# A decoder on eight cores: the order of work at the end of the first cross attention, the place of one load, and the number of warm-up matmuls

## Chip, cores and metric

One Trainium2 chip (trn2), eight cores. Each core runs the same program on its own share of the rows; no core waits for another. The metric is the device time of the slowest core, in microseconds.

## The reference

Two batches of 512 rows of width 128 pass through six sublayers. Each is followed by adding the input and a layer norm over the 128 columns:

```python
x = _layernorm(x + _L0_attn_ref(x, ...))     # 16 heads, 16 keys per row from the sequence
x = _layernorm(x + _L0_xattn_ref(x, ctx))    # 16 heads of 64, 77 context rows, masked
x = _layernorm(x + _L0_ffn_ref(x, ...))      # shared + top 2 of 8 experts, GELU, 512 wide
x = _layernorm(x + _L1_attn_ref(x, ...))     # recurrent state per head (delta rule)
x = _layernorm(x + _L1_xattn_ref(x, ctx))    # 16 heads of 8, 77 context rows
x = _layernorm(x + _L1_ffn_ref(x, ...))      # shared + top 2 of 8 experts, SiLU, 352 wide
```

where `_layernorm` is `(x - mean) / sqrt(var + 1e-5)`.

## The kernel before, in words

**Tiles.** A core owns one tile of 128 rows (`OT` = 3, the last of its four) and works on the `HT` = 4 tiles up to it, in the layout 128 rows on the partitions. Everything is written by hand: one instruction stream per engine, and semaphores between them. The streams below are in program order, and each engine takes its own strictly in that order.

**Loads** are all issued by SyncE, in the order of the list `LOADS` (line 263): `x`, `x_oth`, `ident`, `wa`, `cols`, `head8`, and further ones. `ident` (the identity used for transposes) and `cols` (nine columns of gains and biases, 4.5 KB) share one semaphore (`TOGETHER`, line 290), so `need(pe, "ident")` waits for both. Behind the list come nine staged weight sets `cw` of the first feed-forward; the last nine loads, the sets `fw` of the second feed-forward (line 422), wait for splits of `cw` or `fw` sets that free their stage.

**Start.** TensorE runs `W[0]` = 17 matmuls on zeros (line 1486; `W` is at line 61), waits for `ident` and transposes the four normalized tiles z (line 1492). ScalarE copies them with gain and bias from `cols`; then come the matmuls with `wa` (line 1498) and, by the same line 1492, transposes of the differences between z and its neighbours, `a_zo`, which VectorE makes half by half (lines 1051 to 1054) from `x_oth`.

**First cross attention** (VectorE from line 1112). It goes over `UNITS` = 8 half tiles in 11 steps `i`; `u = i - 3` is the unit whose probabilities are transposed, `t = u // 2` its tile. In a step VectorE copies transposed probabilities out of PSUM when `u` is odd (line 1118), reduces the maxima and sums of other units, and splits a weight set (`split_c`: the low half of an f16 pair, line 1095). It adds a tile's result from PSUM to `pre` (`b_add`, line 1098) when `u` is even and takes its statistics (line 1145) when `u` is odd. In step 8 it also splits set 5 (line 1139).

**Norm of the first three tiles.** Behind the loop stand the means (line 1147), the variances plus epsilon (line 1148), GpSimd's root (line 441, `pow` with -0.5, in the order of `v_ready`), and `apply` (line 917), which writes `res` and counts up `z_ready`. Then the fourth tile: `b_add(OT)`, statistics, variance, root with `low_x` of the first three tiles beside it (line 1160), `apply`. TensorE transposes three tiles at once and the fourth behind it (line 1663), with warm-up matmuls between, and starts the feed-forward (line 1687). VectorE adds a bias row (line 1165) and waits in `gap` (line 994) for the router's logits.

**ScalarE** waits at line 658 for split 5 before the first GELU, because its output overlies the stages of `cw` sets 0 to 3. **GpSimd** clears `d_L` (line 464) behind the root of the second attention's keys; at that time VectorE writes z for the second attention (`turned_set`, line 1228), which ScalarE takes at line 531 behind its weight sets 4 to 6 (lines 543 and 550).

Of the kernel before, what the change touches and what calls it, by code (L numbers as in the profile page):

```python
# [11 lines left out]
ALU = mybir.AluOpType  # L12
# [12 lines left out]
HT = S // P  # L25
OT = HT - 1
# [6 lines left out]
UNITS = 2 * HT  # L33
# [24 lines left out]
KB = GH * GK + GH  # L58


W = (17, 2, 4, 5, 3, 18, 4, 1, 19, 3, 3, 12, 8, 3, 17, 3, 0, 5, 2, 0, 3, 2, 4, 2, 2, 6)


XS, WS, HS = 2.0 ** 10, 2.0 ** 6, 2.0 ** 4
# [29 lines left out]
def program(nc, a):  # L94
    ctx = ExitStack()
    with ctx:
# [11 lines left out]
        cols = sb("cols", [P, len(COLS)])  # L108
# [34 lines left out]
        res = sb("res", [P, HT, D])  # L143
        pre = sb("pre", [P, HT, D])
        bn6 = sb("bn6", [P, B * HT, 6])
        bn2 = sb("bn2", [P, B * HT, 2])
        rt = sb("rt", [P, 3, 64])
# [110 lines left out]
        def s(name):  # L258
            if name not in sems:
                sems[name] = sem(name)  # L260
            return sems[name]

        LOADS = [("x", res[:, :, :], a["x"].rearrange("(t p) d -> p t d", p=P)),
                 ("x_oth", a_oth, a["x_oth"].rearrange("(t p) d -> p t d", p=P)),
                 ("ident", ident[:, :], a["ident"]),
                 ("wa", wa[:, :, :], a["wa"]),
                 ("cols", cols[:, :], a["cols"]),
                 ("head8", tabs[:, 0:P], a["tabs"][:, 0:P]),
                 ("ctxT", ctxT[:, :], a["ctxT"]),
                 ("wxkv", wxkv, a["wxkv"]),  # L270
# [28 lines left out]
        def need(eng, *names):  # L299
            for n in names:  # L300
                if n in LATER_NAMES:

                    eng.wait_ge(s("in_later"), 16 * len(LATER))
                elif n in BEHIND_NAMES:
                    eng.wait_ge(s("in_behind"), 16 * len(BEHIND))
                else:
                    eng.wait_ge(loaded(n), 16 * len(TOGETHER.get(n, (n,))))


        X, F, G, EX, H = range(5)  # L310
# [30 lines left out]
        IN_B = 6  # L341
# [7 lines left out]
        def c_done(eng, e):  # L349

            eng.wait_ge(s("c_split"), e + 1)
# [77 lines left out]
        def _(pool):  # L429
# [7 lines left out]
            def root(n, v, y, rows=P):  # L437

                pool.wait_ge(s("v_ready"), roots[0] + 1)
                roots[0] += 1  # L440
                nc.gpsimd.tensor_tensor(y, v, minus_half[0:rows, 0:1].to_broadcast([rows, n]), ALU.pow).then_inc(  # L441
                    s("v_root"), 1)
# [18 lines left out]
            pool.wait_ge(s("d_zero"), 1)  # L461
            nc.gpsimd.memset(inv_x[:, 0:HB * CH:CH + 1], 1.0).then_inc(s("d_zero"), 1)
            root(HT, rt[:, 0, HT:2 * HT], rt[:, 2, HT:2 * HT])
            nc.gpsimd.memset(d_L, 0.0)
            nc.gpsimd.memset(e_kT[:, EP:EK * P], 0.0).then_inc(s("d_zero"), 1)

# [55 lines left out]
        def _(act):  # L522
# [132 lines left out]
            nc.scalar.activation(xT[:, P * OT:S], ps[:, OWN_BANK, 0:P], ACT.Copy).then_inc(s("xT_ready"), 1)  # L655
            need(act, "fb1")

            c_done(act, IN_B - 1)
            for g in range(NE):
                if g >= 2:  # L660

# [186 lines left out]
        def _(dve):  # L848
            done = [0]

            def link(ins, between=None):

                done[0] += 1
                ins.then_inc(s("dve_chain"), 1)
                at = done[0]
                if between:
                    between()
                dve.wait_ge(s("dve_chain"), at)
# [17 lines left out]
            def root(y, ins, between=None):  # L876

                ins.then_inc(s("v_ready"), 1)
                roots[0] += 1
                at = roots[0]  # L880
                if between:
                    between()
                dve.wait_ge(s("v_root"), at)
                return y
# [19 lines left out]
            def stats(src, t0, t1, at=0):  # L904

                for t in range(t0, t1):
                    ins = nc.vector.bn_stats(bn6[:, at + t, :], src[:, t, :])
                return ins

            def means(t0, t1):  # L910
                for t in range(t0, t1):
                    ins = nc.vector.bn_aggr(bn2[:, t, :], bn6[:, t, :])
                link(ins)

            def apply(src, dst, y, t0=0, t1=HT, at=0, tell=False):
                for t in range(t0, t1):
                    ins = nc.vector.tensor_scalar(dst[:, t, :], src[:, t, :], bn2[:, at + t, 0:1], y[:, t - t0:t - t0 + 1],
                                                  ALU.subtract, ALU.mult)
                    if tell:
                        ins.then_inc(s("z_ready"), 1)  # L920
                return ins
# [170 lines left out]
            def split_c(e):  # L1092

                c_high_done(dve, e)
                nc.vector.scalar_tensor_tensor(cw[:, 1, e, :], c_stage[e], WS, cw[:, 0, e, :], ALU.mult,  # L1095
                                               ALU.subtract).then_inc(s("c_split"), 1)
# [16 lines left out]
            for i in range(NI):  # L1113
                u = i - LAG
                t = u // 2
                if u >= 0 and u % 2 == 1:
                    dve.wait_ge(s("b_turn_ps"), 3 * t + 2)
                    nc.vector.tensor_copy(b_pT[:, 4:8, :], ps[:, 5, :].rearrange("p (c n) -> p c n", n=P)).then_inc(  # L1118
                        s("b_pT_dve"), 1)
                if i < UNITS:  # L1120
                    dve.wait_ge(s("b_sc"), i + 1)
                    nc.vector.tensor_reduce(per_head(i, B_MAX).rearrange("p (b j) -> p b j", b=2), score_ps(i), AX.X,  # L1122
                                            ALU.max, negate=True).then_inc(s("b_max"), 1)
                if i in TAKEN:
                    take_max(i)
                if i in BESIDE:
                    split_c(BESIDE[i])
                if 1 <= i <= UNITS:
                    dve.wait_ge(s("b_exp"), i)
                    link(nc.vector.tensor_reduce(per_head(i - 1, B_SUM), unit(i - 1), AX.X, ALU.add))  # L1130
                    nc.vector.reciprocal(per_head(i - 1, B_RS), per_head(i - 1, B_SUM)).then_inc(s("b_rs"), 1)  # L1131
                if i == UNITS:

                    dve.wait_ge(s("b_rs"), UNITS)
                    q = slice(UH // 2, UH)
                    nc.vector.tensor_tensor(unit(UNITS - 1)[:, q, :], unit(UNITS - 1)[:, q, :],
                                            per_head(UNITS - 1, B_RS)[:, q].unsqueeze(2).to_broadcast([P, UH // 2, CTX]),
                                            ALU.mult).then_inc(s("b_prob_dve"), 1)
                    split_c(IN_B - 1)
                if u >= 2 and u % 2 == 0:  # L1140
                    b_add(t - 1)
                if u >= 2 and u % 2 == 1:

                    dve.wait_ge(s("b_yadd"), t)
                    ins = stats(pre, t - 1, t)
            link(ins)
            means(0, OT)
            apply(pre, res, root(rt[:, 2, 0:OT], nc.vector.tensor_scalar(rt[:, 0, 0:OT], bn2[:, 0:OT, 1], EPS, None,
                                                                         ALU.add)), 0, OT, tell=True)
            b_add(OT)  # L1150
            dve.wait_ge(s("b_yadd"), HT)
            link(stats(pre, OT, HT))
# [20 lines left out]
                return ins  # L1173


            need(dve, "tabs")
            gap(6)

# [999 lines left out]
```

## Time and profile before

| what | us |
|---|---|
| three runs, median (lowest, highest) | 194.12 (193.9, 194.84) |
| the profiled execution, its own time | 194.11 |
| its span, slowest core (core 3) | 192.3 |
| spans of all cores | 189.6 to 192.3 |
| busy on core 3: TensorE, VectorE, ScalarE, GpSimd | 175.8, 142.6, 130.8, 53.8 |

The span runs from the first to the last instruction of a core; the execution's time has what lies around it too. All times within the span are counted from its start. In a row of the timeline the first number is the start, the second the duration of the whole group, "xN" the number of instructions merged in it, and the bracket gives the idle time of the engine before it and what ended that. PE is TensorE, PEld its weight loads, DVE VectorE, ACT ScalarE, POOL GpSimd, SPq SyncE's queue. PEclk is the granted TensorE clock, 1.00 being 2.4 GHz.

### The profile page before, as it was taken

The page shows a single profiled execution, that of the slowest core. Times are in us where ns is not written, and L with a number is a line of the kernel's source. Part 1 is how long each engine was busy: PE and PEld are TensorE (multiplying, and loading weights), DVE is VectorE, ACT ScalarE, POOL GpSimd, SP SyncE. Part 2 cuts the span into 40 slices and gives each one's busy share as a digit, 9 for nine tenths or more (in the row PEclk, how much of TensorE's full clock was granted, in tenths as well). Part 3 has the DMA queues.
Part 4 walks back from the last instruction along what each step waited for, and adds up shares of the span by engine and source line. Part 5 has one row for each costly group of instructions (what it writes and reads, how often), then busy time and mean ns, then how long its engine had stood idle before and what let it go on. Part 6 is the DMA issues. An engine that isn't in the chain of part 4 may idle for free.

```text
span 192.3 us, 5393 instructions; the slowest of 8 cores (189.6 to 192.3 us)
## 1 busy us (share of the span) xinstructions
PE 175.8 (91%) x2194; PEld 129.2 (67%) x2194; DVE 142.6 (74%) x404; ACT 130.8 (68%) x280; POOL 53.8 (28%) x54
## 2 busy tenths in 40 slices
PE   7499999899897999999999998999999998899890
PEld 2268978687584577667777864675987544559790
DVE  2917989979896598999999998899422455448973
ACT  3054887996952999998999998676445863415550
POOL 6400002342422000000051003320899435023461
PEclk9969999999999999999999999999999999999999
DMA  4799999800412001204029410000000000000000
GB/s 129 185 266 397 288 272 336 199 14 0 123 31 95 0 0 28 100 3 123 3 53 354 143 68 0 3 5 0 3 7 3 3 0 3 0 0 3 2 5 15
DMA packets 7377, 15.69 MB, mean 82 GB/s; under 512 B 1955, under 2 KB 4235, under 8 KB 7256
## 3 DMA queue, kind: packets, MB, share of 16 engines
q1 hardware_dynamic: 7352, 15.35, 26.0%
q8 instruction: 17, 0.28, 0.6%
q14 instruction: 8, 0.07, 0.1%
HBM read 15.28 MB, written 0.07 MB: 80 GB/s over the span
## 4 chain that ended last, share of the span: by engine, by line
PE 54%; DVE 24%; ACT 9%; issue 4%; DMA 3%; POOL 3%; SPq 1%; POOLq 0%; DVEq 0%; ACTq 0%
PE ps L1687 11%; PE ps L1698 10%; PE ps L1814 5%; PE ps L1481 4%; DMA cols<-in_cols 3%; DVE cwf L1095 3%; PE ps L1498 3%; PE ps L1585 2%; PE ps L1636 2%; DVE sm L1122 2%; DVE sm L1130 2%; ACT arena L550 2%; DVE hid L1343 2%; PE ps L1891 2%; PE ps L2066 2%
## 5 line engine op out<-in xcount | busy, mean ns | idle before, releaser
L1481 PE MATMUL ps<-warm 128*128 128x512 f16 (+1 forms) x135 | 33.5, 388 | 1.2 <-DVE warm L1036 1.2
L441 POOL TENSOR_TENSOR rt<-rt,minus_half 128x1 f32<-128x1 f32 (+3 forms) x12 | 11.0, 914 | 71.1 <-DVE rt L1198 37.3
L1698 PEld LDWEIGHTS ps<-cwf,arena 128*128 128x128 f16 x432 | 24.8, 98 | 1.9
L1698 PE MATMUL ps<-cwf,arena 128*128 128x128 f16 x432 | 25.4, 219 | 0.0
L668 ACT ACTIVATE hid<-ps,fb 128x512 f32<-128x512 f32 x36 | 24.0, 690 | 1.9 <-PE ps L1687 1.7
L1182 DVE SCALAR_TENSOR_TENSOR arena<-hid,arena 128x512 f16<-128x512 f32 x36 | 23.2, 686 | 2.9 <-ACT arena L673 2.9
L1687 PE MATMUL ps<-arena,cwf 128*128 128x512 f16 x108 | 24.8, 379 | 0.0
L1481 PEld LDWEIGHTS ps<-warm 128*128 128x128 f16 x135 | 13.2, 102 | 13.8 <-issue 1.9
L673 ACT ACTIVATE arena<-hid 128x512 f16<-128x512 f32 x36 | 21.8, 637 | 0.0
L447 POOL TENSOR_TENSOR arena<-arena,sm 128x616 f32<-128x616 f32 (+1 forms) x8 | 9.5, 1188 | 37.2 <-DVE sm L1131 37.2
L1687 PEld LDWEIGHTS ps<-arena,cwf 128*128 128x128 f16 x108 | 10.3, 98 | 11.2 <-ACT arena L651 0.2
L503 POOL TENSOR_TENSOR arena<-arena 128x1152 f16<-128x1152 f32 x5 | 11.8, 2378 | 3.0 <-ACT arena L550 3.0
L2066 PE MATMUL ps<-hid,arena 128*128 128x128 f16 x162 | 10.5, 219 | 0.9 <-DVE hid L1449 0.9
L1172 DVE SCALAR_TENSOR_TENSOR pre<-ps,comb,pre 128x128 f32<-128x128 f32 x36 | 10.6, 343 | 0.4 <-PE ps L2080 0.2
L1636 PE MATMUL ps<-arena 128*128 128x128 f32 (+1 forms) x80 | 10.3, 277 | 0.4 <-DVE arena L1118 0.4
L1585 PE MATMUL ps<-arena,xT 128*128 128x308 f32 x32 | 10.6, 421 | 0.0
L1636 PEld LDWEIGHTS ps<-arena 128*128 128x128 f32 (+1 forms) x80 | 9.7, 191 | 1.3 <-DVE arena L1118 1.0
L2066 PEld LDWEIGHTS ps<-hid,arena 128*128 128x128 f16 x162 | 9.4, 98 | 1.5 <-DVE hid L1449 1.2
L543 ACT ACTIVATE arena<-arena 128x1152 f16<-128x1152 f32 x9 | 10.4, 1156 | 0.0
L1388 DVE TENSOR_TENSOR arena<-ps,arena 128x64 f32<-128x64 f32 x14 | 3.2, 225 | 8.8 <-PE ps L1891 8.8
L517 POOL TENSOR_TENSOR hid<-hid 128x384 f16<-128x384 f32 x8 | 7.2, 914 | 8.9 <-ACT hid L830 8.9
L623 ACT ACTIVATE arena<-ps,sm 128x77 f32<-128x77 f32 x40 | 9.3, 368 | 0.5 <-DVE sm L1122 0.5
(296 smaller groups left out, 363.4 us busy)
## 6 DMA issues: line engine op xcount, KB each, us to landing
arena<-in_fw SPq DMA_DIRECT2D x9, 576.0 KB, 3.8
arena<-in_cw SPq DMA_DIRECT2D x5, 512.0 KB, 19.4
hid<-in_cw SPq DMA_DIRECT2D x4, 512.0 KB, 10.4
wx<-in_wxkv SPq DMA_DIRECT2D x1, 768.0 KB, 9.2
tabs<-in_tabs SPq DMA_DIRECT2D x1, 764.0 KB, 18.7
wx<-in_wxq SPq DMA_DIRECT2D x1, 512.0 KB, 10.0
wx<-in_wxo SPq DMA_DIRECT2D x1, 512.0 KB, 9.4
rows<-in_rows SPq DMA_DIRECT2D x1, 452.0 KB, 16.1
```

The source lines that it names most:

```text
L441: nc.gpsimd.tensor_tensor(y, v, minus_half[0:rows, 0:1].to_broadcast([rows, n]), ALU.pow).then_inc(s("v_root"), 1)
L503: nc.gpsimd.tensor_tensor(fw[:, 1, e, :], f_stage[:, e % FSLOTS, :], fw[:, 0, e, :], ALU.subtract).then_inc(s("f_split_pool"), 1)
L668: nc.scalar.activation(hid[:, g % 2, c, :], ps[:, c, :], ACT.Gelu_apprx_tanh, bias=fb1[:, g, c:c + 1], scale=1.0 / (XS * WS)).then_inc(s(" ...
L673: nc.scalar.activation(hp[:, g % 2, 0, c - 1, :], hid[:, g % 2, c - 1, :], ACT.Copy, scale=HS).then_inc(s("c_high"), 1)
L1172: ins = nc.vector.scalar_tensor_tensor(pre[:, t, :], y, by, pre[:, t, :], ALU.mult, ALU.add)
L1182: nc.vector.scalar_tensor_tensor(hp[:, g % 2, 1, c, :], hid[:, g % 2, c, :], HS, hp[:, g % 2, 0, c, :], ALU.mult, ALU.subtract).then_inc(s ...
L1481: mm(ps[:, bank, at:at + w], warm[:, 0:128], warm[:, 0:w], start=start, stop=True, skip_group_check=not start)
L1585: ins = mm(ps[:, bank, 0:UC * CTX], xT[:, 128 * t:128 * t + 128], b_z[:, o:o + UC * CTX], start=False, stop=True, skip_group_check=True)
L1636: ins = mm(ps[:, Y_BANK[t], 0:128], b_pT[0:w, k, :], b_vo[0:w, k, :], start=(k == 0), stop=(k == XK - 1))
L1687: ins = mm(ps[:, c, :], cw[:, p, g, 128 * c:128 * c + 128], xs[:, q, :], start=(i == 0), stop=(i == 2))
L1698: ins = mm(out, hp[:, g % 2, p, c, 128 * t:128 * t + 128], cw[:, q, g, F0 + D * c:F0 + D * c + D], start=(first and i == 0), stop=(c == C0 ...
L2066: ins = mm(ps[:, 2 + 2 * (g % 2) + up, P * c:P * c + P], fw[:, p, g, o:o + P], f_xs[:, q, :], start=(i == 0 and c == 0), stop=(i == 2), sk ...
```

## The change

The load of `cols` moves ahead of `wa`. The warm-up matmuls at the start go from 17 to 21. In the first cross attention the third tile's statistics, the means of three tiles and their variances move from the loop's last step and from behind the loop into step 9 (`u == UNITS - 2`), behind `b_add(2)` and ahead of the last copy; the wait for the root stays behind the loop. The split of set 5 moves from step 8 to behind the norm and the bias row, ahead of `gap(6)`. ScalarE's wait is for split 3 in place of split 5. GpSimd waits for the four tiles of z ahead of clearing `d_L`.

```diff
-W = (17, 2, 4, 5, 3, 18, 4, 1, 19, 3, 3, 12, 8, 3, 17, 3, 0, 5, 2, 0, 3, 2, 4, 2, 2, 6)
+W = (21, 2, 4, 5, 3, 18, 4, 1, 19, 3, 3, 12, 8, 3, 17, 3, 0, 5, 2, 0, 3, 2, 4, 2, 2, 6)
...
                  ("ident", ident[:, :], a["ident"]),
+                 ("cols", cols[:, :], a["cols"]),
                  ("wa", wa[:, :, :], a["wa"]),
-                 ("cols", cols[:, :], a["cols"]),
...
             root(HT, rt[:, 0, HT:2 * HT], rt[:, 2, HT:2 * HT])
+            pool.wait_ge(s("z_ready"), TILES_BEFORE[G] + HT)
             nc.gpsimd.memset(d_L, 0.0)
...
-            c_done(act, IN_B - 1)
+            c_done(act, 3)
...
-                    split_c(IN_B - 1)
                 if u >= 2 and u % 2 == 0:
                     b_add(t - 1)
-                if u >= 2 and u % 2 == 1:
+                if u == UNITS - 2:
+
+                    dve.wait_ge(s("b_yadd"), OT)
+                    link(stats(pre, OT - 1, OT))
+                    means(0, OT)
+                    nc.vector.tensor_scalar(rt[:, 0, 0:OT], bn2[:, 0:OT, 1], EPS, None, ALU.add).then_inc(
+                        s("v_ready"), 1)
+                    roots[0] += 1
+                if u >= 2 and u % 2 == 1 and t < OT:
 
                     dve.wait_ge(s("b_yadd"), t)
-                    ins = stats(pre, t - 1, t)
-            link(ins)
-            means(0, OT)
-            apply(pre, res, root(rt[:, 2, 0:OT], nc.vector.tensor_scalar(rt[:, 0, 0:OT], bn2[:, 0:OT, 1], EPS, None,
-                                                                         ALU.add)), 0, OT, tell=True)
+                    stats(pre, t - 1, t)
+            dve.wait_ge(s("v_root"), roots[0])
+            apply(pre, res, rt[:, 2, 0:OT], 0, OT, tell=True)
             b_add(OT)
...
+            split_c(IN_B - 1)
             need(dve, "tabs")
             gap(6)
```

## Rows read from the trace of the kernel before

**Rows 1.** Spans and mean granted clock of four of the eight cores.

```profile
core 0: 190.6 us, clock 0.997
...
core 2: 190.8 us, clock 0.998
core 3: 192.3 us, clock 0.990
...
core 6: 190.5 us, clock 0.998
```

**Rows 2.** Core 3: a load with its time to landing, then the timeline to 11 us.

```profile
cols<-in_cols SPq DMA_DIRECT2D x1, 4.5 KB, 6.2
...
1.19 5.21 PE L1481 MATMUL ps<-warm 128*128 128x512 f16 x17 [1.19 <-DVE warm L1036]
...
9.04 0.66 PE L1492 MATMUL ps<-ident,z 128*128 128x128 f32 x4 [2.65 <-DMA cols<-in_cols]
...
9.82 0.43 DVE L1053 TENSOR_TENSOR arena<-z,arena 128x256 f32<-128x256 f32 x1
...
10.29 0.69 PE L1498 MATMUL ps<-xT,wa 128*128 128x256 f32 x2 [0.16 <-ACT xT L563]
```

**Rows 3.** Timeline of the start: three rows of core 0, two of core 6.

```profile
8.96 0.66 PE L1492 MATMUL ps<-ident,z 128*128 128x128 f32 x4 [1.98 <-DMA cols<-in_cols]
...
10.39 0.43 DVE L1053 TENSOR_TENSOR arena<-z,arena 128x256 f32<-128x256 f32 x1
...
11.37 0.38 PE L1492 MATMUL ps<-ident,arena 128*128 128x128 f32 x2
...
8.34 0.66 PE L1492 MATMUL ps<-ident,z 128*128 128x128 f32 x4 [1.16 <-DMA cols<-in_cols]
...
10.28 0.42 DVE L1053 TENSOR_TENSOR arena<-z,arena 128x256 f32<-128x256 f32 x1
```

**Rows 4.** Core 3 by windows: busy PE, PEld, DVE, ACT, POOL; PEclk, DMA, GB/s.

```profile
12.00:14.50 2.50, 2.50 (x9) 1.79 (x8) 0.01 (x1) 0.90 (x2) 0.00 (x0) 0.55 1.07 309
```

**Rows 5.** Core 3, timeline of the end of the first cross attention.

```profile
52.96 1.50 PE L1636 MATMUL ps<-arena 128*128 128x128 f32 x12
...
54.14 1.72 DVE L1095 SCALAR_TENSOR_TENSOR cwf<-arena,cwf 128x1024 f16<-128x1024 f32 x1
...
55.86 2.65 PE L1636 MATMUL ps<-arena 128*128 128x128 f32 x20
...
56.18 0.68 DVE L1118 COPY arena<-ps 128x512 f32<-128x512 f32 x1
...
56.78 0.28 DVE L907 BATCH_NORM_STATS2 bn<-pre 128x6 f32<-128x128 f32 x1
56.91 1.41 PEld L1636 LDWEIGHTS ps<-arena 128*128 128x128 f32 x12 [0.18 <-DVE arena L1118]
...
57.69 0.85 POOL L441 TENSOR_TENSOR rt<-rt,minus_half 128x3 f32<-128x3 f32 x1 [2.91 <-DVE rt L1148]
...
58.57 0.86 DVE L917 TENSOR_SCALAR res<-pre,bn,rt 128x128 f32<-128x128 f32 x3 [0.96 <-POOL rt L441]
...
59.35 0.28 DVE L1100 TENSOR_TENSOR pre<-ps,pre 128x128 f32<-128x128 f32 x1
```

**Rows 6.** Core 3 by windows, the first feed-forward; columns as above.

```profile
63.00:110.00 47.00, 47.00 (x515) 34.21 (x513) 41.87 (x98) 45.06 (x79) 3.34 (x3) 1.00 0.25 79
```

**Rows 7.** Core 3, timeline: VectorE at the router's logits.

```profile
64.63 0.19 DVE L994 TENSOR_TENSOR sm<-ps,rows 128x32 f32<-128x32 f32 x1 [1.63 <-PE ps L1656]
```

**Rows 8.** Core 3, timeline ahead of and in the second attention's start.

```profile
115.92 0.95 POOL L464 MEMSET hid<- 128x1024 f32 x1
116.08 1.52 DVE L917 TENSOR_SCALAR z<-pre,bn,rt 128x128 f32<-128x128 f32 x4
...
117.18 1.16 ACT L550 ACTIVATE arena<-arena 128x1152 f32<-128x1152 f32 x1
...
120.30 0.42 DVE L1274 TENSOR_TENSOR arena<-arena 128x256 f32<-128x256 f32 x1 [0.24 <-ACT arena L699]
```

## The prediction

> **What bounds the kernel now.** I read the cores first, since the time is that of the slowest. Core 3 takes 192.3 us, core 2 190.8, core 0 190.6, core 6 190.5 [rows 1]; the page's head gives 189.6 for the fastest. Core 3 alone has a mean clock of 0.990. So what only core 3 gains counts down to the next core; below that, all eight must move.
>
> Second, the start of core 3 [rows 2]. TensorE's 17 warm-up matmuls run from 1.19 to 6.40. The first transposes start at 9.04, after 2.65 us of idleness that the load of `cols` ends: `ident` and `cols` share one semaphore, and `cols` stands in the queue behind the 256 KB of `wa`. Issued at 2.78 and landed 6.2 us later, it comes at 9.0. What is to be transposed has been there for long, as VectorE is by then at differences made from it. In core 0 the same transposes start at 8.96 after 1.98 us of idleness, in core 6 at 8.34 after 1.16 [rows 3].
>
> Third, the clock by windows. From 12.0 to 14.5 core 3 is granted 0.55 [rows 4]: it stands mostly at 1.2 GHz, not 2.4, and TensorE is busy the whole time (2.50 of 2.50). It had been idle for 2.65 us before; core 0, idle for 1.98, has a mean clock of 0.997 over the whole span. The price: the two spans are 1.7 apart, the starts 0.08, so 1.6 us.
>
> Fourth, the timeline of the end of the first cross attention [rows 5]. VectorE does the split of weight set 5 (54.14, 1.72 us), then the copy that TensorE awaits (56.18), then the third tile's statistics (56.78); GpSimd's root follows (57.69 to 58.54) and three normalizations (58.57 to 59.43). Only behind these stands the addition of the fourth tile, at 59.35, although its matmuls end at 55.86 + 2.65 = 58.51. From that addition on, norm, transpose and conversion are one chain up to the feed-forward, where TensorE has no gap: from 63 to 110 it is busy 47.00 us of 47 at clock 1.00 [rows 6]. What is gained ahead of it goes through.
>
> **The change, part by part.** The sum is made against the profiled execution: a span of 192.3 us and 194.11 in all, so 1.81 lie around the span. The median of the runs shown, 194.12, is the same to 0.01.
>
> *`cols` ahead of `wa`.* Every load takes one place in the queue, and `cols` is issued 0.47 earlier, at 2.31. If it lands earlier by that alone, it comes at 8.5 in core 3; this is the upper end, as it also passes 256 KB. The lower end is set elsewhere. The transposes of the second half of the differences follow the first ones by 11.37 - 8.96 = 2.41 us in core 0, and they need VectorE's second subtraction, which the change doesn't touch: it ends at 10.39 + 0.43 = 10.82 there, at 10.70 in core 6 and at 10.25 in core 3 [rows 2, 3]. A start before 10.82 - 2.41 = 8.41 in core 0, 8.29 in core 6 or 7.84 in core 3 brings nothing more. Gains: 0.55 in core 0, 0.05 in core 6, and in core 3 from 0.5 to 1.2; I take 0.7, nearer to the row of `cols` itself. `wa` moves to where `cols` is, 9.0; its first matmul stands 10.29 - 9.04 = 1.25 us behind the start, so at 9.6 for a start at 8.35, and has 0.6 to spare. Were the start 7.84, it would be at 9.1 and still just in time. The loads behind keep their places.
>
> *Four more warm-ups.* The 17 take 0.31 us each on average, at two rates that differ by two; so four more take between 0.6 and 1.2. TensorE is free at 7.0 to 7.6 in core 3 and at the latest at 6.98 + 1.2 = 8.2 in core 0, before the starts reckoned above: no cost. Idleness left in core 3: at most 8.5 - 7.0 = 1.5 us, less than the 1.98 that did core 0 no harm. I take it that the fall goes: 1.6 us in core 3, nothing elsewhere. This is the least certain term; its ends are 0 and 1.6.
>
> *Third sum and root ahead of the copy.* The third tile's matmuls end at 52.96 + 1.50 = 54.46 [rows 5]. With the split gone VectorE is free by then. Addition at 54.5, statistics 0.3 later, and from statistics to root 57.69 - 56.78 = 0.91 as now: the root runs from 55.7 to 56.6. The copy comes behind the variances, at about 55.7, where it now starts at 56.18. TensorE's weight load waited 0.18 us for it, so the fourth tile's matmuls end at 58.33. Three normalizations (0.86) from 56.6 end at 57.5, before that. The fourth addition then starts 0.1 behind its matmuls, at 58.45 for 59.35: 0.9 us, on every core alike. The bounds: no more than 59.35 - 58.33 = 1.0; and nothing, if the three transposes and the low part that VectorE computes before the last norm turn out to be the longer way. I take 0.9, because those transposes also stand right behind the matmuls and move as far. GpSimd is asked for the same roots in the same order, nothing is queued behind them that someone awaits, and the link from the second tile's statistics to the means is only shifted.
>
> *The last split behind the norm.* It now stands ahead of the router's logits, for which VectorE waits 1.63 us until 64.63 [rows 7]. That wait is its cover: beside GpSimd's products it took 1.72, here GpSimd is idle. Without the cover it would cost its whole length, with it at most 0.1; I take 0. ScalarE's wait is changed to split 3, as its output overlies stages 0 to 3 only. SyncE issues the second `fw` load behind this split, so later by as much, and everything behind it in that queue waits for later splits anyway; ScalarE reads it three groups on.
>
> *GpSimd waits for z before it clears `d_L`.* Today the clearing starts at 115.92 and the normalizations at 116.08; four take 1.52 us, where three alone took 0.86, so 0.4 is lost [rows 5, 8]. I take 0 for its return: ScalarE, which must take the turned z, is at its own weights until 117.18 + 1.16 = 118.34, and z is complete at 117.60 even now. The clearing then meets the second normalization, which feeds a later stage; VectorE waits 0.24 us behind it. The Trainium skill (SBUF — State Buffer, section SBUF: two separate sides) says that GpSimd and a VectorE operation in a two-port mode shut each other out for a whole instruction. By that rule alone the sum would be 0.4 lower if z were the limit, and the trace's 1.52 us agrees with the shutting out.
>
> **The sum.** Core 3: 192.3 - 1.6 - 0.7 - 0.9 = 189.1. Core 0: 190.6 - 0.55 - 0.9 = 189.15; core 2 starts and ends like it, 189.35. Core 6: 190.5 - 0.05 - 0.9 = 189.55, now the slowest. With 1.81: 191.4 us, 2.7 less, or 1.4%. Some 0.5% (1 us) is what a measurement of this kernel can tell from no change.
>
> **The rivals.**
> *A core still falls to the low clock.* It gains the start and the norm alone: 192.3 - 0.7 - 0.9 + 1.81 = 192.5. For it: all eight cores must hold, at landings that differ from core to core. Against it: at most 1.5 us of idleness where 1.98 did no harm. The Trainium skill (TensorE: Matmul & The Clock Gate, section The HAM clock gate) says that the gate follows recent activity on a clock of its own, which the kernel's start doesn't reset; by that the same gap can spare one core and hit another. 0.15.
> *The norm's gain is swallowed.* The low part or the copy is late, and 0.9 becomes 0.2: core 6 gives 190.25 + 1.81 = 192.1. Against it: the copy has 0.5 us to spare. 0.09.
> *Both together:* 192.3 - 0.5 - 0.2 + 1.81 = 193.4, which can't be told from no change. 0.09.
> *Slower.* With the gaps ahead of it changed, the clock of a core falls in the solid stretch of the feed-forward. t us at half rate cost t/2 there, since nothing is idle. It decides above 7.4 us, where 3.7 eat the 2.7 gained and 1 more; 8 us give 191.4 + 4 = 195.4. Against it: that stretch is granted 1.00. 0.05.
> *The forecast:* 0.62.
>
> **How the numbers follow.** Faster: 0.62 + 0.15 + 0.09 = 0.86; same 0.09; slower 0.05. The range reaches down to 190.4, where core 6 would be no later than core 3 at the best end of its start: 192.3 - 1.6 - 1.2 - 0.9 + 1.81. It reaches up to 193.2, past the first two rivals.
>
> **What would show it.** The root of the first three tiles ended before the last copy's matmuls, and the fourth addition about 0.1 behind the last L1636; the first transposes at 7.8 to 8.5 on all cores, with under 1.5 us of idleness before them; a clock of 1.00 from 9.6 to 14.5; L994 still waiting, if only for a moment. A slowest core near 190.8 with a low clock in its start would be the first rival; a fourth addition on time and a last transpose that isn't, the second. A slowest core whose clock is low after 60 would prove the forecast wrong altogether.

## The result and the profile after

The changed kernel takes 193.76 us, the median of 20 runs (192.5 to 196.18); the kernel before, run beside it 20 times, 194.75 us. The ratio is 0.9954, with an interval of 0.9935 to 0.9974: 1.0 us less, where 2.7 were forecast. The interval leaves out 1, and the gain is just under the 0.5% named ahead as what a measurement can tell. The 194.75 is also 0.6 above the 194.12 of the three runs that the forecast started from. Ratios and medians of spans leave out a slower state, which either kernel falls into now and then and in which the cores of one die (0 to 3 or 4 to 7) take some per cent longer at a lower clock. The profiled execution took 193.58 us, with a span of 191.8 on its slowest core.

The cores first; these rows answer to [rows 1].

```profile
core 0: 191.7 us, clock 0.974
core 1: 190.9 us, clock 0.981
core 2: 191.1 us, clock 0.983
core 3: 190.2 us, clock 0.981
core 4: 189.8 us, clock 0.987
core 5: 190.9 us, clock 0.988
core 6: 191.8 us, clock 0.978
core 7: 189.8 us, clock 0.989
```

Core 3 went from 192.3 to 190.2, as was wanted. But cores 0 and 6 went up, to 191.7 and 191.8, and no core has a mean clock over 0.989, where before only one was below 0.997. So three stretches have to be looked at: the start, the end of the cross attention, and wherever the clock is low.

The start of core 0 (its rows of before are [rows 3]): a load with its time to landing, and then the timeline.

```profile
cols<-in_cols SPq DMA_DIRECT2D x1, 4.5 KB, 4.2
```

```profile
1.19 7.39 PE L1488 MATMUL ps<-warm 128*128 128x512 f16 x21 [1.19 <-DVE warm L1037]
...
2.31 0.43 SPq L407 DMA_DIRECT2D cols<-in_cols  x1
...
6.51 1.11 DVE L918 TENSOR_SCALAR z<-res,bn,rt 128x128 f32<-128x128 f32 x4
...
8.42 0.60 PE L1499 MATMUL ps<-ident,z 128*128 128x128 f32 x4
```

`cols` is there at 2.31 + 4.2 = 6.5, and z at 6.51 + 1.11 = 7.62. The transposes start at 8.42 and wait for neither: the row has no idle time, since TensorE is still at its 21 warm-ups, until 1.19 + 7.39 = 8.58 by the modelled ends. They are 0.5 us earlier than before.

The end of the first cross attention, by the timeline of core 0. It answers to [rows 5].

```profile
53.13 0.17 DVE L1147 TENSOR_SCALAR rt<-bn 128x3 f32<-128x3 f32 x1
53.21 0.68 DVE L1119 COPY arena<-ps 128x512 f32<-128x512 f32 x1
...
53.38 0.85 POOL L441 TENSOR_TENSOR rt<-rt,minus_half 128x3 f32<-128x3 f32 x1 [0.96 <-DVE rt L1147]
...
53.49 2.40 PE L1643 MATMUL ps<-arena 128*128 128x128 f32 x20
...
54.26 0.86 DVE L918 TENSOR_SCALAR res<-pre,bn,rt 128x128 f32<-128x128 f32 x3 [0.37 <-POOL rt L441]
...
55.93 0.29 DVE L1101 TENSOR_TENSOR pre<-ps,pre 128x128 f32<-128x128 f32 x1 [0.81 <-PE ps L1643]
...
59.62 1.22 DVE L1096 SCALAR_TENSOR_TENSOR cwf<-arena,cwf 128x1024 f16<-128x1024 f32 x1
...
61.19 0.19 DVE L995 TENSOR_TENSOR sm<-ps,rows 128x32 f32<-128x32 f32 x1 [0.35 <-PE ps L1663]
```

The root is done at 54.23, the normalizations at 55.12, and the fourth addition starts 0.04 us behind the last matmul (53.49 + 2.40 = 55.89), which VectorE now waits for. The split of set 5 takes 1.22 us in place of 1.72 and ends before the logits; L995 still waits 0.35 where it waited 1.63 [rows 7].

Then the clock, by windows of core 0, of core 4 from the next die, and the last two of core 6. The columns are those of [rows 4].

```profile
60.00:98.00 38.00, 38.00 (x400) 27.17 (x399) 34.59 (x85) 36.52 (x64) 3.11 (x2) 1.00 0.24 70
99.00:114.00 15.00, 15.00 (x163) 11.50 (x161) 12.86 (x38) 13.85 (x21) 0.85 (x1) 0.82 0.41 127
126.00:127.00 1.00, 1.00 (x7) 0.66 (x6) 0.96 (x3) 0.61 (x3) 0.00 (x0) 0.57 0.00 0
127.00:128.00 1.00, 1.00 (x4) 0.45 (x3) 0.93 (x4) 1.00 (x6) 0.00 (x0) 0.50 0.00 0
...
100.00:101.00 1.00, 1.00 (x19) 1.00 (x17) 0.60 (x2) 1.00 (x3) 0.00 (x0) 0.81 1.13 262
105.00:106.00 1.00, 1.00 (x22) 1.00 (x20) 1.00 (x2) 1.00 (x3) 0.00 (x0) 1.00 0.64 69
...
147.00:148.00 1.00, 0.07 (x8) 0.02 (x4) 0.19 (x1) 0.97 (x2) 0.00 (x0) 0.98 0.00 0
148.00:149.00 1.00, 1.00 (x36) 0.83 (x36) 0.22 (x1) 1.00 (x2) 0.16 (x1) 0.50 0.00 0
```

Two things stand here that the profile of before has nowhere. In the solid feed-forward, cores 0 to 3 are granted 0.81 from 98 or 99 to 114 or 115, and cores 4 to 7 from 99 or 100 to 105 or 106. That is neither 1.2 nor 2.4 GHz. Behind it, core 0 falls to 1.2 GHz (0.50) at 126 and core 6 at 148, the latter right after a microsecond in which TensorE was busy for 0.07.

A third thing is smaller. On six of the eight cores TensorE stops once, between 147 and 149, for 0.38 to 0.93 us inside a run of small matmuls, and the profile shows nothing that it waits for ("issue"); before, no core has a stop over 0.33 us of this kind in that stage. Core 6, the longest:

```profile
147.98 0.43 PE L1885 MATMUL ps<-arena,wx 32*32 32x64 f32 x8 [0.93 <-issue]
```

Cut into stages, the two profiled executions compare so (us; the times are starts of first matmuls):

| stage | before | after |
|---|---|---|
| start to projection (L1522, now L1529) | 14.6 to 15.5, core 3 17.3 | 14.4 to 15.2 |
| projection to first feed-forward matmul | 44.9 to 45.0 | 43.9 (core 7 44.4) |
| feed-forward to L1750, now L1757 | 56.8 | 58.1 on cores 0 to 3, 57.1 to 57.4 on 4 to 7 |
| from there to L1996, now L2003 | 40.2 to 40.6 | 40.2 to 41.3, core 0 41.7, core 6 43.3 |
| rest | 33.1 to 33.2 | 33.1 to 33.4 |

For core 6 that is -0.6 for the start, -1.0 for the norm, +0.3 for the feed-forward and +2.6 for the stage behind it, 1.3 in all: 190.5 to 191.8. What the change was made for is there on every core, and on the slowest core something else took more than that away. Whether that something is the change's doing is the question.

### The profile page after: what moved, and what is told of

It is laid out like the page before. It is cut to its first block, busy times and chain, and to the rows that moved or that the text cites. A ratio compares the mean times of both kernels' runs of the same rounds, so it can differ in the third digit from the quotient of the medians.

```text
span 191.8 us, 5402 instructions; the slowest of 8 cores (189.8 to 191.8 us)
## 1 busy us (share of the span) xinstructions
PE 177.1 (92%) x2198; PEld 129.3 (67%) x2198; DVE 141.9 (74%) x404; ACT 130.7 (68%) x280; POOL 54.0 (28%) x54
## 4 chain that ended last, share of the span: by engine, by line
PE 56%; DVE 24%; ACT 9%; issue 5%; POOL 3%; DMA 2%; POOLq 0%; DVEq 0%; ACTq 0%
PE ps L1694 11%; PE ps L1705 10%; PE ps L1821 5%; PE ps L1488 5%; PE ps L1643 3%; DVE cwf L1096 3%; DVE sm L1123 2%; ACT arena L551 2%; DVE hid L1350 2%; PE ps L1505 2%; POOL rt L441 2%; PE ps L2073 2%; ACT arena L544 2%; DMA res<-in_x 2%; PE ps L1898 2%
## 5 line engine op out<-in xcount | busy, mean ns | idle before, releaser
L1488 PE MATMUL ps<-warm 128*128 128x512 f16 (+1 forms) x139 | 35.1, 394 | 1.2 <-DVE warm L1037 1.2
L1694 PE MATMUL ps<-arena,cwf 128*128 128x512 f16 x108 | 25.4, 385 | 0.0
L1488 PEld LDWEIGHTS ps<-warm 128*128 128x128 f16 x139 | 13.7, 103 | 14.8 <-issue 2.8
```

Of the source, the lines that this page charges most:

```text
L1488: mm(ps[:, bank, at:at + w], warm[:, 0:128], warm[:, 0:w], start=start, stop=True, skip_group_check=not start)
L1694: ins = mm(ps[:, c, :], cw[:, p, g, 128 * c:128 * c + 128], xs[:, q, :], start=(i == 0), stop=(i == 2))
```

## The experiments

Two theories. **A:** the new code brings on the changes of clock, with its warm-ups or by moving the work that follows. **B:** they come and go from one execution to the next in either kernel; the 1.6 us of core 3 were such an accident, and the change is worth what it does on every core, about 1.3 us. Three groups, each on one chip with runs of the kernel before beside it; the chips differ.

### First group: both kernels again, and two parts

`c_before` is the kernel before, unchanged, and `c_after` the changed one.

> The kernel before, unchanged, once more, to see the clock of all its runs. In the changed kernel's trace all eight cores are granted 0.81 from about 99 to 105 (cores 4 to 7) or to 114 us (cores 0 to 3). Theory A, the change brings this level about: no stretch at 0.81 here, mean clocks of 0.99 and above on cores 0 to 3. Theory B, it comes and goes with the chip and the hour: it shows here as well, with mean clocks of 0.97 to 0.985 on cores 0 to 3. Ratio to itself 1.00 either way.

> The changed kernel, unchanged, beside it on the same chip. Both theories: ratio 0.995, the level of 0.81 from about 99 us on. Theory A: only here and in those below that hold the responsible part.

`e_after_w17` is the changed kernel with the old number of warm-ups:

```diff
-W = (21, 2, 4, 5, 3, 18, 4, 1, 19, ...
+W = (17, 2, 4, 5, 3, 18, 4, 1, 19, ...
```

> The changed kernel with 17 warm-ups in place of 21. Theory C, four more instruction pairs at the start shift the places at which TensorE waits for its own instructions: the 0.4 us wait within the matmuls against the state (L1885, near 147 us) goes or moves, and the stretch from the recurrence to the second cross attention is 0.6 us shorter. Theory D, those waits have nothing to do with it: they stay. For the clock: idleness before the first transposes 0.85 us longer; if the warm-ups are what prevents the early fall, one core in eight or so falls to 1.2 GHz at 10 us. The level of 0.81 at 99 us stays by theory A if it comes from the attention's end, and goes if it comes from the start.

`e_cross_only` is that with the old order of loads as well, so the start is as before; the end of the cross attention and the two waits, of ScalarE and of GpSimd, are changed:

```diff
-                 ("cols", cols[:, :], a["cols"]),
                  ("wa", wa[:, :, :], a["wa"]),
+                 ("cols", cols[:, :], a["cols"]),
```

> The end of the cross attention alone: third sum and root ahead of the copy, last split behind the norm, ScalarE's and GpSimd's waits as in the changed kernel; start as before (cols behind wa, 17 warm-ups). From the first transpose to the first feed-forward matmul 1.1 us less than before on every core. If that carries through: 0.994 to 0.995. If the level of 0.81 follows from this part, it shows here at about 100 us and takes back up to 1.3 us on cores 0 to 3.

The kernel before took 195.94 us on this chip. Ratios to it: `c_before` 0.9966 (0.993 to 1.0003), `c_after` 0.9943 (0.9904 to 0.9981), `e_after_w17` 0.9935 (0.9899 to 0.997), `e_cross_only` 0.9976 (0.993 to 1.0021). The intervals overlap; the spans of all cores are the sharper measure. Their median over the runs is 192.6 for the kernel before, 191.5 for `c_after`, 191.15 for `e_after_w17` and 191.5 for `e_cross_only`: 1.1, 1.45 and 1.1 less. `c_before`, the same kernel as the one beside it, has 192.8: 0.2 between equal kernels is what this measure leaves open. By the ratio `e_cross_only` stayed above the 0.994 to 0.995 expected.

The profile of `c_before` decides between A and B. Here are cores 0 and 4 by windows, in the kernel without the change:

```profile
87.00:97.00 10.00, 10.00 (x114) 7.17 (x112) 9.52 (x21) 9.27 (x17) 0.42 (x1) 1.00 0.17 59
...
101.00:110.00 9.00, 9.00 (x107) 7.16 (x105) 8.25 (x17) 8.16 (x14) 0.00 (x0) 0.83 0.66 219
110.00:117.00 7.00, 7.00 (x60) 4.42 (x58) 5.63 (x26) 6.89 (x8) 2.00 (x3) 0.82 0.04 15
...
72.00:79.00 7.00, 7.00 (x69) 5.03 (x68) 5.81 (x11) 6.14 (x12) 0.00 (x0) 0.89 0.31 84
79.00:87.00 8.00, 8.00 (x104) 6.35 (x103) 7.29 (x13) 7.73 (x14) 0.00 (x0) 1.00 0.04 6
87.00:97.00 10.00, 10.00 (x94) 6.68 (x92) 9.33 (x21) 8.63 (x16) 0.00 (x0) 0.87 0.18 58
```

Cores 0 to 3 have one stretch of 15 us at 0.81 and take 58.1 to 58.2 us for the feed-forward stage, as in the changed kernel; cores 4 to 7 have three short ones and take 59.4 to 59.8. Core 1 falls to 1.2 GHz at 127 to 131. Core 3 starts with a full clock and reaches the projection as fast as the others. So the 0.81 and the late falls belong to the kernel before as well, and the early fall isn't a trait of core 3. Theory A is out for both. In `c_after` cores 0 and 1 fall at 126 to 130, and the stage there takes 43.0 and 42.6 us. The stops inside L1885 (L1878 in the kernel before) don't hang on the number of warm-ups at the start, as `e_after_w17` was to tell: with 17 they stand on five of the eight cores.

### Second group: the parts of the cross attention

`e_root_only` is the kernel before with the third statistics and the root's request ahead of the last copy, the split left where it was:

```diff
-                if u >= 2 and u % 2 == 1:
+                if u == UNITS - 2:
+
+                    dve.wait_ge(s("b_yadd"), OT)
+                    link(stats(pre, OT - 1, OT))
+                    means(0, OT)
+                    nc.vector.tensor_scalar(rt[:, 0, 0:OT], bn2[:, 0:OT, 1], EPS, None, ALU.add).then_inc(
+                        s("v_ready"), 1)
+                    roots[0] += 1
+                if u >= 2 and u % 2 == 1 and t < OT:
...
```

> The kernel before with the third sum and root ahead of the copy alone; the split of set 5 stays ahead of both. If the split in front is what makes everything late (my account), then nothing is gained: the third addition still starts behind it at about 56, the copy moves from 56.2 to about 57.1 and TensorE's last matmuls with it. Stage from the projection to the first feed-forward matmul 44.9, from 44.7 to 45.3 and not 43.9; ratio 1.00. Rival: the order of root and copy is the gain by itself; then 44.1 and 0.995.

`e_split_only` is the kernel before with the split alone moved:

```diff
-            c_done(act, IN_B - 1)
+            c_done(act, 3)
...
-                    split_c(IN_B - 1)
...
+            split_c(IN_B - 1)
             need(dve, "tabs")
```

> The kernel before with the last split moved behind the norm alone (ScalarE waits for split 3); third statistics still behind the copy. My account: copy at about 55.6 and not 56.2, root 0.6 earlier, fourth addition 0.6 to 0.7 earlier and not 0.9: stage 44.2 to 44.4. Rival (the split is the whole of it): 43.9.

`e_no_zwait` is the changed kernel with 17 warm-ups and without GpSimd's wait:

```diff
             root(HT, rt[:, 0, HT:2 * HT], rt[:, 2, HT:2 * HT])
-            pool.wait_ge(s("z_ready"), TILES_BEFORE[G] + HT)
             nc.gpsimd.memset(d_L, 0.0)
```

> The changed kernel with 17 warm-ups and without GpSimd's wait for z ahead of clearing d_L. My account: the four normalizations take 1.52 us again, as beside the clearing before, and nothing is lost, since ScalarE is busy until later: the stage from the first feed-forward matmul to the keys is the same to 0.1 on cores at the same clock, ratio to the run with the wait 1.000. Rival: z was the limit, and it comes 0.4 us later.

`e_w8_13` is the changed kernel with 17 warm-ups at the start and 13 in place of the 19 ahead of the second attention's solve:

```diff
-W = (21, 2, 4, 5, 3, 18, 4, 1, 19, ...
+W = (17, 2, 4, 5, 3, 18, 4, 1, 13, ...
```

> The changed kernel with 17 warm-ups at the start and 13 in place of 19 ahead of the solve (near 126 to 130 us). In one core of four to eight the clock is at 1.2 GHz there, and 19 warm-ups then last 5.7 us, not 4.3, and keep TensorE from the solve, which VectorE has ready. If this is the price of that fall: no core with 41.7 or more from the keys to the second cross attention for that reason, the slowest core 0.5 to 1 us earlier, ratio 0.988 to 0.991. Rival: with fewer warm-ups the clock falls in the solve itself; then cores with 1.2 GHz at 130 to 136 and no gain or a loss.

The kernel before took 196.91 us. Ratios: `e_root_only` 0.9989 (0.9966 to 1.0011), `e_split_only` 0.9969 (0.9943 to 0.9995), `e_no_zwait` 0.9932 (0.9899 to 0.9965), `e_w8_13` 0.9922 (0.9898 to 0.9946). The stage from the projection to the feed-forward, which no change of clock touches, is cleaner: 45.0 to 45.1 on all cores with the root alone, 44.3 with the split alone, 43.9 with both. The root alone brings nothing, the split alone two thirds, and the last 0.4 needs both. The median spans say the same: 193.6 for the kernel before, 194.0 with the root alone, 193.15 with the split alone. The timelines of core 4 say why. First `e_root_only`:

```profile
51.34 1.72 DVE L1095 SCALAR_TENSOR_TENSOR cwf<-arena,cwf 128x1024 f16<-128x1024 f32 x1
...
54.24 0.69 DVE L1118 COPY arena<-ps 128x512 f32<-128x512 f32 x1
...
54.98 1.60 PE L1641 MATMUL ps<-arena 128*128 128x128 f32 x12 [0.87 <-DVE arena L1118]
```

With the split in front, the copy comes so late that TensorE idles 0.87 us for it, where only its weight load waited 0.18 before [rows 5]: the root's work was put on the path of the copy. Then `e_split_only`:

```profile
53.37 2.40 PE L1636 MATMUL ps<-arena 128*128 128x128 f32 x20
...
54.57 0.85 POOL L441 TENSOR_TENSOR rt<-rt,minus_half 128x3 f32<-128x3 f32 x1 [2.28 <-DVE rt L1147]
55.45 0.86 DVE L917 TENSOR_SCALAR res<-pre,bn,rt 128x128 f32<-128x128 f32 x3 [0.96 <-POOL rt L441]
...
56.23 0.28 DVE L1100 TENSOR_TENSOR pre<-ps,pre 128x128 f32<-128x128 f32 x1
```

Its copy is on time, but the root is asked for behind it; the addition starts at 56.23, 0.46 us behind the matmuls' end at 55.77. In the changed kernel that gap is 0.04.

GpSimd's wait does what it says and is worth nothing. The four normalizations (now L918) take 1.11 us in the changed kernel, against 1.52 without the wait, where they run beside the clearing (L464); the last of ScalarE's weight conversions is the limit either way. Core 4 of the changed kernel, and then of `e_no_zwait`:

```profile
113.03 1.11 DVE L918 TENSOR_SCALAR z<-pre,bn,rt 128x128 f32<-128x128 f32 x4
...
114.01 1.17 ACT L551 ACTIVATE arena<-arena 128x1152 f32<-128x1152 f32 x1
...
114.21 0.95 POOL L465 MEMSET hid<- 128x1024 f32 x1 [1.28 <-DVE z L918]
...
116.65 0.83 ACT L700 ACTIVATE arena<-ps 128x256 f32<-128x256 f32 x2 [0.81 <-PE ps L1757]
```

```profile
115.33 0.95 POOL L464 MEMSET hid<- 128x1024 f32 x1
115.49 1.52 DVE L917 TENSOR_SCALAR z<-pre,bn,rt 128x128 f32<-128x128 f32 x4
...
116.39 1.17 ACT L550 ACTIVATE arena<-arena 128x1152 f32<-128x1152 f32 x1
...
119.03 0.83 ACT L699 ACTIVATE arena<-ps 128x256 f32<-128x256 f32 x2 [0.81 <-PE ps L1756]
```

From the end of the conversion to L700 (L699) it is 1.47 us in both. The feed-forward stage of cores 4 to 7 takes 59.2 us in `e_no_zwait`, as on cores 6 and 7 of `e_w8_13`, which has the wait and as many short stretches at 0.81.

The price of a late fall can be read off two cores of the changed kernel, core 0 with it and core 6 without it at this place, and off core 2 of `e_w8_13`, which fell at 126 to 129. The first two rows are core 0's, and the view ends within its solve; the next two are core 6's.

```profile
126.57 5.74 PE L1488 MATMUL ps<-warm 128*128 128x512 f16 x19
...
132.24 0.96 PE L1821 MATMUL ps<-arena,cwf 64*64 64x96 f32 x18
...
124.85 4.27 PE L1488 MATMUL ps<-warm 128*128 128x512 f16 x19
...
129.40 1.87 PE L1821 MATMUL ps<-arena,cwf 64*64 64x96 f32 x40 [0.28 <-DVE cwf L1366]
```

```profile
126.63 4.25 PE L1488 MATMUL ps<-warm 128*128 128x512 f16 x13
...
130.81 1.87 PE L1821 MATMUL ps<-arena,cwf 64*64 64x96 f32 x40
```

With a full clock the 19 take 4.27 us and the solve waits 0.28 for VectorE, 4.55 from first to first. At the low clock they take 5.74, and the solve stands behind them: 5.67. That is 1.1 us of the fall's 1.5. With 13 this fallen core needs 4.18 from first to first and 40.2 us for the stage, as a core that didn't fall. By the ratio, 0.9922 for the 0.988 to 0.991 expected, the gain can't be told from `e_no_zwait`, which keeps the 19. No core of its profile is low between 130 and 136, as the rival had it.

One core of `e_w8_13` shows the risk of the new order of loads. The first matmul on `wa`, core 5:

```profile
10.75 0.70 PE L1505 MATMUL ps<-xT,wa 128*128 128x256 f32 x2 [2.00 <-DMA wa<-in_wa]
```

`wa` took 7.9 us to land there, against 4.5 to 6.1 in the cores of the changed kernel, and that core reached its projection 1.2 us later than cores that had their transposes as early. It isn't alone: `wa` landed after 7.2 to 7.9 us on 4 of the 64 profiled cores with the new order, and after 6.2 at most on the 48 with the old one.

### Third group: the parts of the start, and both kernels without the 0.81

`e_cols_only` is the kernel before with `cols` ahead of `wa`, and `e_w21_only` the kernel before with 21 warm-ups:

```diff
-                 ("wa", wa[:, :, :], a["wa"]),
                  ("cols", cols[:, :], a["cols"]),
+                 ("wa", wa[:, :, :], a["wa"]),
```

> The kernel before with the load of cols ahead of wa alone. My account of the start: the first transposes come at 7 to 8 instead of 8 to 9, but the projection follows only as far as VectorE's second subtraction allows, 14.2 to 15.0 for 14.6 to 15.6 before: 0.3 to 0.5 us per core, cross-attention stage 44.9, ratio 0.998. Rival: the whole advance goes through, 0.9 us, ratio 0.995; or nothing does.

```diff
-W = (17, 2, 4, ...
+W = (21, 2, 4, ...
```

> The kernel before with 21 warm-ups alone. If a fall of the clock at 10 to 15 us is rare (one core in forty of the traces so far), four more warm-ups bring nothing that can be seen: first transposes as before or up to 0.2 later where the warm-ups outlast the load, ratio 0.999 to 1.001. If such a fall is what makes the slowest core, as I forecast, 1.6 us come back: 0.992.

`c_after2` is the changed kernel once more, and `v_both` the version that the second group pointed to, with 17 warm-ups at the start and 13 ahead of the solve (the edit of `e_w8_13`).

> The changed kernel again, five rounds, beside the version below. 0.994 to 0.996.

> The changed kernel with 17 warm-ups at the start and 13 ahead of the solve, as measured before at 0.992, five rounds beside the changed kernel: 0.991 to 0.993, that is 0.2 to 0.4% below it; the gain is in the slowest core, where a fall of the clock at 126 to 130 costs nothing. Rival: no difference beyond the interval.

On this chip the kernel before took 193.27 us, and no core of any of the four profiles was granted 0.81 in the feed-forward. Core 0 of `c_after2`:

```profile
60.00:110.00 50.00, 50.00 (x562) 36.92 (x561) 46.09 (x111) 48.14 (x82) 3.33 (x3) 1.00 0.32 96
```

The stage takes 56.8 us in all four, with the old cross attention and the new. What was measured:

| kernel | ratio (interval) | median span of all cores, before 190.40 | median of the slowest core, before 191.45 |
|---|---|---|---|
| `e_cols_only` | 0.9989 (0.9966 to 1.0011) | 189.90 | 191.30 |
| `e_w21_only` | 1.0008 (0.9987 to 1.0028) | 190.50 | 191.45 |
| `c_after2` | 0.9933 (0.9908 to 0.9958) | 189.10 | 190.40 |
| `v_both` | 0.9965 (0.9931 to 0.9999) | 189.20 | 190.20 |

The order of the loads is worth 0.5 us on a core by this table, and next to nothing on the slowest. By the start of the projection it is 0.3: over all profiles that comes at 14.99 us with the old order and 17 warm-ups (median of 40 cores), at 14.66 with the new order and 17 (40 cores), and at 14.77 with the new order and 21 (24 cores). The first transposes come 0.9 earlier (8.36 and 7.49), and VectorE holds back the rest. The warm-ups are worth nothing, and perhaps cost 0.1; the 1.6 us that they alone were to give the slowest core by the forecast's account (0.992) aren't there (1.0008). The changed kernel gains 1.3 on a core and 1.05 on the slowest: the norm's 1.0 and 0.2 to 0.3 of the start. `v_both` was expected 0.2 to 0.4% below the changed kernel and is no better: it takes a fall's price away at one place only, and core 4 of its profile fell at 147 to 150, where its span became 191.2.

## Why the prediction was right or wrong

**The norm (0.9) was right,** a little undersized: 1.0 on seven cores and 0.6 on core 7, for a reason that stays open, and 1.0 again on every core of `c_after`. It came by the chain as laid out: root done before the last matmuls, addition right behind them (0.04 for the 0.1 reckoned). Most of it was the split's absence, though, and the root earns its 0.4 only with the split gone. The rival that this gain is swallowed is refuted.

**The start was right in kind.** Five cores start their transposes at 7.3 to 8.1, none later than 8.7, and the projection comes at 14.4 to 15.2. The bound by VectorE's second subtraction was drawn from a VectorE whose own start differs from run to run; core 6, reckoned at 0.05, gained 0.6. Its size was too large for a usual core: 0.55 and 0.7 were reckoned for cores 0 and 3, and by the start of the projection the new order is worth 0.3, and 0.2 together with the warm-ups. "The loads behind keep their places" left out that `wa`, now issued 0.47 later, lands late on a core now and then: `c_after2`'s slowest core is one of these (7.5 us, projection at 15.7).

**"No cost" for the warm-ups was slightly wrong.** They were reckoned to end at 8.2 at the latest, and on core 0 they end at 8.58, after z and `cols` are there. They take 0.43 us each at first and 0.21 later, and the moment at which that changes differs from execution to execution: 17 of them end at 6.98 on core 0 of the profile of before and at 7.98 on core 0 of `c_before`. Between 17 and 21 the median span differs by 0.35 us in the first group and by 0.1 in the third, both against the 21, and with the new order the start of the projection by 0.1; but `v_both`, with 17, is 0.1 behind `c_after2`. With 0.2 between equal kernels this is a hint and no more.

**The last split and GpSimd's wait (0 and 0) were right.** The feed-forward stage is 56.8 with either place of the split at equal clock. The four normalizations got back 0.41 us and nothing followed. The Trainium skill (SBUF — State Buffer, section SBUF: two separate sides) has GpSimd and VectorE's two-port mode shut each other out; 1.52 us beside the clearing and 1.11 without agree with that, and the other limit named ahead, ScalarE's weights, kept it off the time.

**The step that failed: "I take it that the fall goes: 1.6 us in core 3", and with it that "what only core 3 gains counts down to the next core".** The fall did go, and the time didn't follow. The low clock of core 3 between 10 and 15 is the only one of its kind in the 112 cores of the 14 profiled executions. It belonged to the one execution that the sum was made against: `c_before`, `e_cross_only`, `e_root_only` and `e_split_only` have the 17 warm-ups and the late `cols` too, and keep a full clock at that place on all 32 cores. (Core 3 had also been idle before its first transposes for longer than any other, 2.65 us; core 0 of `e_split_only` was idle for 2.51 and kept its clock. So whether the idleness brought that one fall stays open; that it comes in one core of 40 doesn't.) The first rival took the same view, as it asked only whether that fall remains.

What the slowest core does pay, before the change and after, the profile of before happened to show nowhere. The first such thing is a fall between 124 and 156: 21 of the 112 cores, 11 of 48 with the old end of the cross attention and 10 of 64 with the new, and at least one core in 13 of the 14 executions. The one without is the profile of before. With the 19 warm-ups ahead of the solve, a fallen core without a stop takes 41.5 to 41.8 us for the stage, where the quickest take 40.2, and one with a stop 42.6 to 43.3. In 8 of the 14 executions the slowest core is a fallen one. In the others it had a longer feed-forward at 0.81, a late `wa` or a stop, or, in the profile of before, the early fall. So the sum's way of going down from the slowest to the next core of one profile took a draw for a property. With that term left out, the same working has 0.9 for the norm and 0.05 to 0.7 for the start, 0.95 to 1.6 on a core, where 1.1 to 1.3 were measured. Of the 2.4 us between the forecast 191.4 and the measured 193.8, this term is 1.6, and 0.6 is that the kernel before ran at 194.75 and not at 194.12.

**A small cost was not reckoned, and is not shown to be the change's.** A stop of more than 0.33 us put down to "issue" in the stage behind the feed-forward stands on 11 of the 48 profiled cores with the old end of the cross attention and on 31 of the 64 with the new. Without a fall that stage takes 40.43 us on average with the old (37 cores) and 40.62 with the new (54 cores). But the counts differ as much between executions of like kernels (2 of 8 in `c_after2`, 6 of 8 in the result's profile), and `e_no_zwait`, which has the new end but not GpSimd's wait, has it on one core of eight. No experiment takes these apart.

**The slower rival had the place but not the mechanism.** The clock does drop in the solid feed-forward, to 0.81 and not to 0.50, and with no help from the change. Against the kernel before's own profile that is a loss: 1.3 us for the 15 us stretch on cores 0 to 3, 0.3 to 0.6 for the 5 us on cores 4 to 7. Against the same kernel on the chip of the first group it is none, as `c_before` has it too. It fits the medians of the kernel before (194.75, 195.94, 196.91, 193.27), which lie apart by more than the change is worth: the lowest is from the chip whose profiles show no 0.81. "A slowest core whose clock is low after 60 would prove the forecast wrong altogether" came true, but it tells nothing of the change, as the kernel before does the same.

What starts a stretch of 0.81, why the chips differ in it, what brings a core to fall at 126 while its TensorE is busy, and what stops it inside L1885, no run here shows.

## What to carry to other kernels

Where the time is that of the slowest of eight cores, a stall seen on one core in one execution is no term of a sum until a second execution shows it; price the change by what it does on every core alike, and expect the slowest core to have its own misfortune either way. Compare kernels by stages between fixed instructions and by the median span of all cores: 45.0 against 43.9 stood out here, on all cores but one or two, while the ratio's interval was as wide as the effect. And when two moves are made together, ask what each does alone: the earlier root was worth nothing until the split had left the way of the copy.

## What the runs showed of the hardware

The granted clock of TensorE takes a third value, 0.81, on the four cores of a die or on two of them nearly at once, for some 15 us, or for 4 to 9 us three times over. A feed-forward stage of 56.8 us becomes 58.1 with one long stretch from 99 on, 59.3 with one from 90 on, 59.1 to 59.9 with three short ones, and 60.5 to 61.1 with two long ones inside it. The Trainium skill (TensorE: Matmul & The Clock Gate, section Seeing it yourself) tells of a peak-current limiter that takes a whole die to 13/16 of the clock, 1.95 GHz, under dense matmuls, and holds it there while the load lasts. The value agrees with the rows. The grouping by die agrees in the result and the first group; in the profiles of the second, cores 0 and 1 had other stretches than cores 2 and 3. The holding doesn't agree, since the stretches end under the same load, and on the chip of the third group the same matmuls on all eight cores ran at 1.00 for 50 us.

A fall to 1.2 GHz at 126 cost 1.5 us, and 1.1 of that by the warm-up matmuls that stand ahead of work: 19 of them grew from 4.27 to 5.74 us and kept TensorE from a solve that was ready. Such a fall came after two microseconds in which TensorE was busy all the time, as on core 0 of the changed kernel.

The same transfer of 256 KB, `wa`, landed 4.5 to 6.2 us after its issue at 2.31 (48 cores), and 4.4 to 7.9 us after its issue at 2.78 (64 cores). An order of loads that fits one profile has no margin against that.
